# Causal mask of a decoder layer's self scores set by GpSimd after the exponential, small matmuls widened, filler matmuls in TensorE's waits, and new orders

## The chip, the cores and the metric

One NeuronCore of a Trainium2 chip runs the whole kernel. The metric is device time in microseconds from start to end of the execution, as the median of the runs. The engines are named as the profile names them: PE is TensorE, DVE VectorE, ACT ScalarE, POOL GpSimd, SP the queue of SyncE.

## What is computed

A decoder layer on x of shape (4, 256, 256), in fp32, with a context of the same shape:

```python
x = x + rms_norm(self_attention(layernorm(x)) @ w_proj) * norm_w       # 16 heads of 16, 4 key/value heads, rope, causal
x = x + cross_attention(layernorm(x), context)                         # 16 heads of 16, rms-normed q and k, biases
x = x + ffn(layernorm(x))                                              # 8 experts of 176, top 2, and a shared expert of 352
# inside self_attention
scores = jnp.where(causal, scores, jnp.finfo(scores.dtype).min)
attn = softmax(scores)
```

## The kernel before

The four batches are one after the other in each stage, and the stages of different batches are interleaved. In the names of the steps the last number is the batch: `self_s3.1` is the score matmul of head 3 in batch 1. What each engine does, in which order, is written out by hand in `PLAN`, one list of steps for PE, DVE, ACT, POOL and SP each. No engine departs from its list; semaphores make a step wait for its inputs and for the release of its buffers. `BANKS` gives each output of PE one of seven PSUM banks; the eighth, `Y`, collects the sum of the FFN's down products.

Steps of PE for one batch: `ln0_T` (transposes of the normed x, L1068), `qkv` (L1045), `self_T`, `self_Tk` (transposes of the queries and keys that are cut into three bf16 parts, L1100), `self_m` for each of 16 heads (scores with queries on the partitions, only for the row maxima: L1117 adds the mask, L1118 and L1119 the products), `self_nm` (transposes of the maxima, in two halves, L1141), `self_s` (scores again with keys on the partitions and the maximum subtracted by three more rows: L1158 adds the mask, L1160 and L1161 the products), `self_v` (probabilities times values, four heads in one step, each in a strip of 32 columns of the array, L1187), `self_o`, `self_y`, `self_proj`. Then cross attention (`xq`, `x_T`, `x_m`, `x_nm`, `x_s`, `x_v`, `x_o`, `x_y`, `x_proj`, and `ctx_k`, `ctx_v`), which has no mask. Then the FFN in 14 chunks of 128 hidden columns: `F` (gate and up, 12 matmuls, L1045), `D` (down, 6 matmuls, L1264); its router needs `gl` (turns the logits to tokens, L1232), `cpt` (turns the experts' weights, L1240), and `cb` (spreads them over the hidden columns, L1251), six steps a batch. Products of fp32 values are done as three fp32r matmuls of high and low parts.

Around them: DVE reduces each head's maxima (L883 for self, L885 for cross), copies the values out (L902), makes the rope, the norms and the gating (L1010, L1015). ACT takes the exponential of every head out of PSUM into `prob` (L640), which has `PSLOTS = 5` slots that are free again once the `_v` step of their four heads is done; it also casts the high parts. POOL makes the low parts: of the weights (L701, steps `W`, which end before the FFN may start), of q and k (L495, L503), of the maxima (L756 to L762), of the FFN's activations (L741), and multiplies by the experts' weights (L747). `self_v` of group g waits for the exponentials of heads 4g to 4g + 3.

The matmuls that the change widens are `self_nm` and `x_nm` (128 rows, 24 columns of weights), `cpt` (128 rows, 24 columns), `cb` (24 rows) and `gl` (8 rows).

Of the kernel before, what the change touches and what calls it, by code (L numbers as in the profile page):

```python
# [31 lines left out]
PSLOTS = 5  # L32
VW = 32
# [13 lines left out]
        self_m0.1 self_m1.1 self_y.0 self_m2.1 self_m3.1 self_m4.1 self_m5.1 self_m6.1 ln0_T.2 self_proj.0 self_m7.1 self_m8.1 self_m9.1 ctx_k.1
        self_m10.1 self_m11.1 self_nm0.1 qkv0.2 self_m12.1 self_m13.1 qkv1.2 self_m14.1 self_m15.1 self_s0.1 self_s1.1 self_s2.1 self_s3.1 self_s4.1
        self_s5.1 self_s6.1 self_v0.1 self_nm1.1 ln1_T.0 self_s7.1 self_v1.1 xq.0 self_s8.1 self_s9.1 self_s10.1 self_s11.1 self_s12.1 self_s13.1
        self_s14.1 self_s15.1 self_v2.1 x_T0.0 x_T1.0 x_m0.0 x_m1.0 x_m2.0 x_m3.0 x_m4.0 x_m5.0 x_m6.0 x_m7.0 self_v3.1 x_m8.0 x_m9.0 x_m10.0  # L50
# [1286 lines left out]
```

## Time and profile before

| | |
|---|---|
| median of 3 runs | 355.44 us (354.49 to 355.71) |
| profiled execution | 353.3 us, of which the span from first to last instruction is 351.5 us |
| PE busy | 313.4 us, 89% of the span |
| DVE, ACT, POOL busy | 242.0, 194.4, 188.6 us |
| chain that ended last | PE 72%, DVE 15%, ACT 5%, POOL 4% |
| mean granted TensorE clock | 0.983 of full |

The span has two parts. Up to about 107 us attention of the first batches runs with little else to do beside it, and PE waits now and then. From there the FFN's matmuls fill every hole, and PE hardly waits until the last microseconds. A PE row's start is the moment at which its matmul begins to stream; the duration of one matmul includes the time until its last result is written and overlaps that of the next, so the pace of a stream is read from start to start.

### The profile page before, as it was taken

How to read it: one execution, taken by the hardware profiler on the slowest of the kernel's cores; microseconds unless marked ns; L12 is line 12 of the kernel's file. 1: busy time of each engine (PE TensorE's matmuls, PEld its weight loads, DVE VectorE, ACT ScalarE, POOL GpSimd, SP SyncE). 2: the span in 40 equal slices, each digit the busy share in tenths (PEclk: the TensorE clock that was granted, in tenths of full speed). 3: DMA queues.
4: the chain of work that ended last, by engine and by line, in shares of the span. 5: the costliest groups of instructions: out<-in, count | busy, mean ns of one | idle time of the engine just before them, and what ended most of it. 6: DMA issues, size and time to landing. Idle time of an engine off the chain costs nothing.

```text
span 351.5 us, 7938 instructions
## 1 busy us (share of the span) xinstructions
PE 313.4 (89%) x2868; PEld 260.9 (74%) x2868; DVE 242.0 (69%) x644; ACT 194.4 (55%) x434; POOL 188.6 (54%) x325
## 2 busy tenths in 40 slices
PE   1489869739888999999999999999999999999994
PEld 0477558526646878666888899779989779998994
DVE  5359569858966969985694899847797725566232
ACT  3362984668575477366727635594641663443351
POOL 4576988957844732513545525545643225553573
PEclk9999999987998999999999999999999999999999
DMA  7223286435232502002050200006200100000000
GB/s 259 100 80 95 68 191 134 136 126 138 74 31 65 134 2 60 3 4 63 2 121 1 62 3 2 33 0 121 63 2 3 34 0 2 2 0 33 1 2 30
DMA packets 40731, 20.03 MB, mean 57 GB/s; under 512 B 33148, under 2 KB 39004, under 8 KB 40692
## 3 DMA queue, kind: packets, MB, share of 16 engines
q1 hardware_dynamic: 39072, 17.35, 19.9%
q10 hardware_dynamic: 1620, 2.17, 2.0%
q8 instruction: 23, 0.38, 0.5%
q14 instruction: 16, 0.13, 0.1%
HBM read 10.40 MB, written 1.05 MB: 33 GB/s over the span
## 4 chain that ended last, share of the span: by engine, by line
PE 72%; DVE 15%; ACT 5%; POOL 4%; issue 3%; DMA 1%; ACTq 0%; POOLq 0%; DVEq 0%
PE bank L1045 31%; PE bank L1264 11%; PE bank L1187 7%; DVE mx L885 4%; PE bank L1129 3%; PE bank L1100 3%; DVE mx L883 3%; ACT prob L640 3%; PE bank L1068 2%; PE bank L1251 2%; PE bank L1164 2%; PE bank L1158 2%; PE bank L1165 1%; PE bank L1199 1%; PE bank L1117 1%
## 5 line engine op out<-in xcount | busy, mean ns | idle before, releaser
L640 ACT ACTIVATE prob<-bank 128x384 f32<-128x384 f32 (+1 forms) x128 | 61.7, 549 | 31.0 <-PE bank L1165 12.1
L747 POOL TENSOR_TENSOR stage<-stage 128x256 f32<-128x256 f32 x44 | 32.3, 737 | 45.5 <-DVE stage L1015 32.0
L741 POOL TENSOR_TENSOR act_l<-stage,act_h 128x256 fp32r<-128x256 f32 (+1 forms) x56 | 41.3, 746 | 27.7 <-ACT act_h L673 27.6
L1010 DVE SCALAR_TENSOR_TENSOR stage<-stage,bank 128x256 f32<-128x256 f32 (+1 forms) x56 | 23.0, 414 | 31.6 <-ACT stage L659 31.0
L673 ACT CAST act_h<-stage 128x256 fp32r<-128x256 f32 (+1 forms) x56 | 22.7, 408 | 38.1 <-PE bank L1264 22.4
L885 DVE TENSOR_REDUCE mx<-bank 128x2 f32<-128x512 f32 x64 | 39.8, 681 | 2.5 <-PE bank L1129 2.5
L659 ACT ACTIVATE stage<-bank 128x256 f32<-128x256 f32 (+1 forms) x56 | 21.6, 386 | 26.5 <-PE bank L1045 16.8
L1264 PE MATMUL bank<-wd_h,act_h 128*128 128x256 f32 (+1 forms) x112 | 34.1, 304 | 1.6 <-POOL act_l L741 1.6
L1045 PE MATMUL bank<-fT_h,wg_h 128*128 128x256 f32 (+1 forms) x112 | 34.4, 307 | 0.6 <-DVE fT_l L816 0.6
L883 DVE TENSOR_REDUCE mx<-bank 128x3 f32<-128x384 f32 x64 | 32.0, 549 | 2.2 <-PE bank L1119 2.0
L1264 PE MATMUL bank<-wd_l,act_h 128*128 128x256 f32 (+1 forms) x112 | 31.6, 282 | 0.0
L1264 PE MATMUL bank<-wd_h,act_l 128*128 128x256 f32 (+1 forms) x112 | 31.5, 281 | 0.0
L1045 PE MATMUL bank<-fT_l,wg_h 128*128 128x256 f32 (+1 forms) x112 | 31.4, 280 | 0.0
L1045 PE MATMUL bank<-fT_h,wg_l 128*128 128x256 f32 (+1 forms) x112 | 31.4, 280 | 0.0
L1045 PE MATMUL bank<-fT_h,wu_l 128*128 128x256 f32 (+1 forms) x112 | 31.3, 279 | 0.0
L1045 PE MATMUL bank<-fT_h,wu_h 128*128 128x256 f32 (+1 forms) x112 | 31.3, 279 | 0.0
L1045 PE MATMUL bank<-fT_l,wu_h 128*128 128x256 f32 (+1 forms) x112 | 31.2, 278 | 0.0
L902 DVE COPY oT<-bank 128x256 f32<-128x256 f32 x32 | 13.5, 421 | 16.4 <-PE bank L1187 15.8
L1045 PEld LDWEIGHTS bank<-fT_h,wg_h 128*128 128x128 f32 (+1 forms) x112 | 20.9, 187 | 4.6 <-issue 4.0
L1264 PEld LDWEIGHTS bank<-wd_h,act_h 128*128 128x128 f32 (+1 forms) x112 | 21.2, 190 | 3.9 <-ACT act_h L673 2.0
L1015 DVE SCALAR_TENSOR_TENSOR stage<-stage,bank 128x256 f32<-128x256 f32 (+1 forms) x56 | 22.6, 414 | 0.9
L1100 PE MATMUL bank<-identb,stack 128*96 128x128 bf16 x144 | 12.6, 246 | 10.5 <-POOL stack L503 5.8
(182 smaller groups left out, 980.8 us busy)
## 6 DMA issues: line engine op xcount, KB each, us to landing
stage<-in_wg SPq DMA_DIRECT2D x4, 442.0 KB, 3.2
stage<-in_wu SPq DMA_DIRECT2D x4, 440.0 KB, 3.5
stage<-in_wd SPq DMA_DIRECT2D x4, 384.0 KB, 3.2
x_res<-in_x SPq DMA_DIRECT2D x4, 256.0 KB, 7.0
rot<-in_ctxT ACTq DMA_DIRECT2D x4, 256.0 KB, 2.9
out<-x_res SPq DMA_DIRECT2D x4, 256.0 KB, 2.1
rows<-in_rows ACTq DMA_DIRECT2D x1, 896.0 KB, 7.7
stage<-in_w_attn SPq DMA_DIRECT2D x1, 384.0 KB, 3.7
```

The source lines that it names most:

```text
L640: A.activation(prob[:, prob_turn[kind + "_s", b, h], 0:width], banks[kind + "_s", b, h][:, 0:width], ACT.Exp, scale=HD ** -0.5)\
L673: A.copy(act_p[0][0:r, m % 2], act[0:r, m % 2]).then_inc(ah_ready.sem, 1)
L741: L.tensor_tensor(act_p[1][0:r, m % 2], act[0:r, m % 2], act_p[0][0:r, m % 2], ALU.subtract).then_inc(al_ready.sem, 1)
L747: L.tensor_tensor(act[:, n % 2], act[:, n % 2], cb[:, c // 2 % 2, c % 2 * S:(c % 2 + 1) * S], ALU.mult).then_inc(fc_ready.sem, 1)
L883: ins = V.tensor_reduce(mx[:, :, h], ps[:, 0:3 * P].rearrange("p (b k) -> p b k", k=P), AX.X, ALU.max)
L885: ins = V.tensor_reduce(mx[:, 0:TT, h], two(ps[:]), AX.X, ALU.max)
L1010: V.scalar_tensor_tensor(part, part, 1.0, g, ALU.add, ALU.mult).then_inc(fa_ready.sem, 1)
L1015: V.scalar_tensor_tensor(part, part, 0.5, u, ALU.mult, ALU.mult).then_inc(fb_ready.sem, 1)
L1045: ins = e.matmul(out, lhs[i][:, c, lcols], rhs[j][:, c, rcols], start=n == 0, stop=n == len(todo) - 1, skip_group_check=True)
L1100: ins = e.transpose(heads_of(st, b, g)[:, h, tile(t)], stk[:, t, 4 * g + h, :], identb[:])
L1187: ins = e.matmul(o, v, p, start=kt == 0, stop=kt == TT - 1, skip_group_check=True, tile_position=(0, VW * j))
L1264: ins = e.matmul(two(Y[:])[:, t], act_p[ai][0:r, m % 2, tile(t)], wd[wi][0:r, c, :], start=m == 0 and t == 0 and i == 0, stop=m == NCH - 1 ...
```

## The change

- In batches 1 to 3 `self_s` no longer adds the mask by a matmul. ACT takes the exponential of all 384 columns as before, and POOL sets those above the diagonal to zero: a new step `self_k` for each head, an `affine_select` on 128 x 256 elements of `prob`, in place. `self_v` now waits for POOL's step in these batches; the PSUM bank is free after the exponential, as before. Batch 0 keeps its mask matmul, with the operands the other way round (`mask_q` as weights), so `mask_k` is no longer loaded.
- `self_nm`, `x_nm`, `cpt` have 72 columns of weights, `cb` has 72 rows, `gl` has 104 rows; the new ones are zero. Three memsets on POOL at the start zero `sel_exp`, `mp` and `cp`, and the router's load waits for them on ACT's queue. DVE copies 104 rows of logits instead of 8 and 72 instead of 24 of `cpt`; `gate_tanh` of chunk 0 waits for that copy of the logits. `gt` moves into the stage buffer.
- Seven new PE steps `warm0` to `warm6` hold 12, 8, 19, 5, 10, 9 and 8 matmuls of 512 bf16 columns into `Y`, whose results nobody reads: before and after `ln0_T.0`, after `qkv1.0`, before `self_proj.0`, two around `self_v2.1` (the second just before `x_T0.0`), and before `ln0_T.3`. The first waits for a memset of a `prob` slot that is now DVE's first instruction.
- All five lists and the banks are written anew. No step but those named is added or removed on any engine; `values_out` can run on ACT too, but no list of ACT has it. The keys of batch 0 are now turned before its queries; the context of batch 3 is loaded and used earlier; more heads stand in a row without FFN work between.

```diff
+WIDE = 72
...
-        ln0_T.0 qkv0.0 qkv1.0 self_T0.0 self_T1.0 self_Tk.0 self_T2.0 self_T3.0 self_m0.0 self_m1.0 self_m2.0 self_m3.0 self_m4.0 self_m5.0 ln0_T.1
...
+        warm0.0 ln0_T.0 warm1.0 qkv0.0 qkv1.0 warm2.0 self_Tk.0 self_T0.0 self_T1.0 self_T2.0 self_m0.0 self_m1.0 self_T3.0 self_m2.0 self_m3.0
...
+        self_m11.1 ctx_k.1 self_m12.1 self_m13.1 self_m14.1 self_nm0.1 self_y.0 self_m15.1 warm3.0 self_proj.0 ln0_T.2 self_s0.1 self_s1.1 self_s2.1
...
+        self_s12.1 self_v1.1 self_s13.1 self_s14.1 self_s15.1 warm4.0 self_v2.1 warm5.0 x_T0.0 x_T1.0 x_m0.0 x_m1.0 x_m2.0 x_m3.0 self_v3.1 x_m4.0
...
+WARM = (12, 8, 19, 5, 10, 9, 8,)
+WARM_FIRST = 3
...
-        sel_exp = sb("sel_exp", [3 * E, NEC, P], BF16)
+        sel_exp = sb("sel_exp", [WIDE, NEC, P], BF16)
...
-        mp = sb("mp", [P, 2, TT, 3, NH // 2], BF16)
+        mp_wide = sb("mp", [P, 2, TT, WIDE], BF16)
+        mp = mp_wide[:, :, :, 0:3 * NH // 2].rearrange("p a t (r h) -> p a t r h", r=3)
...
+        selected = [b for name, number, b in tokens("gpsimd") if name == "self_k" and number == 0]
+        exp_taken = sem("exp_taken")
+
+        def taken(b, k):
+            return (exp_taken, selected.index(b) * NH + k) if b in selected else exp_ready["self"](b, k)
...
+                e.wait_ge(wide_zero, 3)
+                for dst, name in ((sel_exp[0:3 * E], "sel_exp"), (iota_e[:], "iota_e")):
+                    e.dma_start(dst, a[name]).then_inc(sel_loaded, 16)
...
-                e.wait_ge(*banks.ready("F", b, n))
+                if n == 0:
+                    e.wait_ge(*lgT_ready(b, 1))
+                else:
+                    e.wait_ge(*banks.ready("F", b, n))
...
+            def causal(b, h):
+                e.wait_ge(*taken(b, h + 1))
+                diagonal = prob[:, prob_turn["self_s", b, h], 0:3 * P].rearrange("p (c q) -> p c q", q=P)[:, 0:3:2]
+                L.affine_select(diagonal, diagonal, pattern=[[0, 2], [1, P]], base=0, channel_multiplier=-1, compare_op=ALU.is_ge, fill=0.0)\
+                    .then_inc(exp_ready["self"].sem, 1)
...
+            for wide in (sel_exp, mp_wide, cp_wide):
+                L.memset(wide[:].bitcast(F32), 0.0).then_inc(wide_zero, 1)
...
+            V.memset(prob[:, 0], 0.0).then_inc(warm_ready, 1)
...
-                        ins = e.matmul(ps[:, tile(t)], mp[:, half, t].rearrange("p r h -> p (r h)"), identb[:], start=True, stop=True,
+                        ins = e.matmul(ps[:, tile(t)], mp_wide[:, half, t], identb[:], start=True, stop=True,
...
-                        e.matmul(diagonal(ps), identb[:], mask_k[:].unsqueeze(1).to_broadcast([P, 2, P]),
-                                 start=True, stop=False, skip_group_check=True)
-                        e.matmul(ps[:, 0:S], kT[:, 0:P], qT, start=False, stop=False, skip_group_check=True)
-                        ins = e.matmul(ps[:, S:S + P], kT[:, P:S], qT[:, P:S], start=False, stop=True, skip_group_check=True)
+                        first = b in selected
+                        if not first:
+                            e.matmul(diagonal(ps), mask_q[:], identb[:].unsqueeze(1).to_broadcast([P, 2, P]),
+                                     start=True, stop=False, skip_group_check=True)
+                        e.matmul(ps[:, 0:S], kT[:, 0:P], qT, start=first, stop=first, skip_group_check=True)
+                        ins = e.matmul(ps[:, S:S + P], kT[:, P:S], qT[:, P:S], start=first, stop=True, skip_group_check=True)
...
-                    ins = e.matmul(banks["gl", b, 0][:, t * E:(t + 1) * E], lgT[FLAST:FLAST + E, tile(t)],
-                                   ident[FLAST:FLAST + E, FLAST:FLAST + E], start=True, stop=True, skip_group_check=True)
+                    ins = e.matmul(banks["gl", b, 0][:, t * E:(t + 1) * E], lgT[0:FLAST + E, tile(t)],
+                                   ident[0:FLAST + E, FLAST:FLAST + E], start=True, stop=True, skip_group_check=True)
...
+            def warm(b, n):
+
+                if n == 0:
+                    e.wait_ge(warm_ready, 1)
+                nothing = prob[:, 0].bitcast(BF16)
+                lhs, rhs = (nothing[:, 0:P], nothing[:, 0:2 * S]) if n < WARM_FIRST else (identb[:], identb[:].unsqueeze(1).to_broadcast([P, 4, P]))
+                for _ in range(WARM[n]):
+                    e.matmul(Y[:], lhs, rhs, start=True, stop=True, skip_group_check=True)
```

## Rows read from the trace of the kernel before

**Rows 1.** Page: PE's busy time, share and instructions.

```profile
PE 313.4 (89%) x2868; PEld 260.9 (74%) x2868; DVE 242.0 (69%) x644; ACT 194.4 (55%) x434; POOL 188.6 (54%) x325
```

**Rows 2.** Stages: us, each engine's busy time and instructions, granted clock, DMA.

```profile
0.00:23.00 23.00, 9.30 (x58) 8.41 (x59) 9.46 (x27) 8.45 (x14) 12.05 (x28) 1.00 0.48 159
23.00:62.00 39.00, 33.70 (x331) 26.39 (x328) 31.79 (x76) 24.79 (x51) 31.87 (x51) 1.00 0.48 116
62.00:79.00 17.00, 10.21 (x114) 6.89 (x114) 12.35 (x35) 12.12 (x28) 12.62 (x21) 0.94 0.44 134
79.00:107.00 28.00, 23.59 (x230) 15.93 (x234) 21.97 (x45) 20.54 (x42) 18.98 (x36) 0.91 0.37 82
107.00:160.00 53.00, 50.75 (x492) 40.06 (x484) 45.75 (x127) 31.95 (x73) 20.79 (x42) 0.97 0.18 42
160.00:345.00 185.00, 184.19 (x1642) 161.74 (x1642) 119.96 (x336) 96.16 (x227) 90.29 (x148) 1.00 0.11 26
345.00:351.50 6.50, 1.66 (x12) 1.49 (x12) 0.69 (x1) 0.41 (x1) 2.04 (x3) 0.89 0.12 40
```

**Rows 3.** Groups of instructions on PE: busy us, mean ns, idle before, releaser.

```profile
L1158 PE MATMUL bank<-mask_k,identb 128*128 128x256 bf16 x64 | 17.7, 277 | 2.1 <-ACT prob L640 0.6 <-DVE mx L883 0.6 <-DVE oT L902 0.5
...
L1251 PE MATMUL bank<-stage,sel_exp 24*128 24x256 bf16 x44 | 8.4, 273 | 0.4 <-DVE stage L1001 0.4
...
L1141 PE MATMUL bank<-identb,mp 128*24 128x128 bf16 x32 | 4.5, 222 | 0.0
...
L1232 PE MATMUL bank<-ident,stage 8*128 8x8 f32 x16 | 2.4, 256 | 0.0
L1240 PE MATMUL bank<-identb,cp 128*24 128x128 bf16 x8 | 1.1, 223 | 0.0
```

**Rows 4.** Timeline of PE, two of three score matmuls of a head.

```profile
71.22 0.27 PE L1158 MATMUL bank<-mask_k,identb 128*128 128x256 bf16 x1
71.34 0.27 PE L1160 MATMUL bank<-QT,KT_s 99*128 99x256 bf16 x1
```

**Rows 5.** Timeline of PE around one transpose of maxima in the FFN's stream.

```profile
267.93 0.28 PE L1045 MATMUL bank<-fT_h,wu_l 128*128 128x256 f32 x1
268.13 0.28 PE L1141 MATMUL bank<-identb,mp 128*24 128x128 bf16 x2
268.34 0.38 PE L1045 MATMUL bank<-fT_h,wg_h 128*128 128x256 f32 x1
268.56 0.28 PE L1045 MATMUL bank<-fT_l,wg_h 128*128 128x256 f32 x1
```

**Rows 6.** Timeline of PE: first products, first and later transposes.

```profile
10.23 0.52 PE L1045 MATMUL bank<-wqkv_h,xT_l 128*128 128x384 f32 x1
10.55 0.52 PE L1045 MATMUL bank<-wqkv_h,xT_h 128*128 128x384 f32 x1
...
19.00 1.30 PE L1100 MATMUL bank<-identb,stack 128*96 128x128 bf16 x10 [5.36 <-POOL stack L503]
...
94.17 0.62 PE L1100 MATMUL bank<-identb,stack 128*96 128x128 bf16 x8 [0.27 <-DVE mx L885]
```

**Rows 7.** One-microsecond windows of PE: busy time, granted clock, DMA.

```profile
83.00:84.00 1.00, 1.00 (x8) 0.59 0.20 38
...
108.00:109.00 1.00, 1.00 (x7) 0.50 0.05 12
```

**Rows 8.** Groups on POOL: busy us, mean ns, idle before, releaser.

```profile
L747 POOL TENSOR_TENSOR stage<-stage 128x256 f32<-128x256 f32 x44 | 32.3, 737 | 45.5 <-DVE stage L1015 32.0 <-ACT stage L666 13.4
...
L756 POOL CAST mp<-mx 128x16 bf16<-128x16 f32 x16 | 3.5, 218 | 24.4 <-DVE mx L890 11.9 <-DVE mx L885 11.4 <-PE bank L1165 0.9
...
L771 POOL MEMSET KT_s<- 3x512 f32 x1 | 0.5, 519 | 0.1
```

**Rows 9.** Timeline of POOL: its first wait after its constants.

```profile
5.05 0.19 POOL L715 TENSOR_TENSOR ve<-mv,small 128x2 f32<-128x2 f32 x1 [3.41 <-DVE mv L799]
```

**Rows 10.** Groups: value products of self attention, and their wait.

```profile
L1187 PE MATMUL bank<-prob,V_s 128*17 128x256 f32 (+1 forms) x256 | 13.5, 329 | 3.2 <-ACT prob L640 3.2
```

More of the change, by code:

```diff
@@ L47 @@
[L47 to L50, printed above, removed]
@@ L63 @@
-        self_v2.3 D7.0 D8.0 F12.0 self_v3.3 F13.0 x_T0.2 self_o0.3 x_T1.2 ln2_T.1 x_m0.2 self_o1.3 cb5.0 D9.0 x_m1.2 x_m2.2 x_m3.2 D10.0 x_m4.2 x_m5.2
-        x_m6.2 self_y.3 D11.0 x_m7.2 D12.0 x_m8.2 x_m9.2 F0.1 self_proj.3 x_nm0.2 F1.1 x_m10.2 x_m11.2 x_m12.2 x_m13.2 F2.1 x_m14.2 F3.1 x_s0.2
-        x_m15.2 x_s1.2 D13.0 x_s2.2 x_s3.2 x_s4.2 gl.1 ctx_v.2 x_nm1.2 D0.1 x_s5.2 x_s6.2 x_v0.2 D1.1 ctx_k.3 x_s7.2 x_s8.2 x_s9.2 D2.1 x_s10.2
-        x_s11.2 x_s12.2 x_v1.2 x_s13.2 ln1_T.3 x_s14.2 cpt.1 x_s15.2 x_v2.2 cb0.1 F4.1 F5.1 x_v3.2 xq.3 x_o0.2 x_o1.2 D3.1 D4.1 cb1.1 x_y.2 F6.1 F7.1
@@ L67 @@
-        x_proj.2 D5.1 cb2.1 F8.1 D6.1 F9.1 D7.1 cb3.1 F10.1 F11.1 x_T0.3 D8.1 x_T1.3 x_m0.3 D9.1 x_m1.3 x_m2.3 x_m3.3 x_m4.3 x_m5.3 cb4.1 F12.1 F13.1
-        ln2_T.2 x_m6.3 x_m7.3 x_m8.3 x_m9.3 D10.1 x_m10.3 x_m11.3 cb5.1 D11.1 F0.2 F1.2 F2.2 x_nm0.3 F3.2 x_m12.3 x_m13.3 x_m14.3 D12.1 x_m15.3 D13.1
-        x_s0.3 x_s1.3 gl.2 ctx_v.3 x_nm1.3 x_s2.3 x_s3.3 D0.2 x_s4.3 x_s5.3 x_s6.3 x_s7.3 x_v0.3 D1.2 x_s8.3 x_s9.3 x_s10.3 x_s11.3 x_s12.3 x_v1.3
-        x_s13.3 D2.2 x_s14.3 x_s15.3 cpt.2 x_v2.3 cb0.2 F4.2 F5.2 x_v3.3 cb1.2 F6.2 F7.2 x_o0.3 x_o1.3 D3.2 D4.2 x_y.3 cb2.2 F8.2 F9.2 x_proj.3 D5.2
@@ new lines @@
+        F8.1 x_m4.3 F9.1 x_m5.3 D7.1 x_m6.3 F10.1 x_m7.3 x_m8.3 F11.1 x_m9.3 x_m10.3 x_m11.3 F12.1 x_m12.3 x_nm0.3 D8.1 D9.1 x_m13.3 x_m14.3 F13.1
+        x_m15.3 ln2_T.2 x_s0.3 x_s1.3 D10.1 x_s2.3 x_s3.3 x_s4.3 x_s5.3 x_nm1.3 D11.1 x_s6.3 x_s7.3 x_v0.3 F0.2 x_s8.3 x_s9.3 x_s10.3 x_s11.3 x_s12.3
+        x_v1.3 D12.1 x_s13.3 x_s14.3 x_s15.3 D13.1 x_v2.3 gl.2 F1.2 D0.2 x_v3.3 F2.2 x_o0.3 x_o1.3 cpt.2 F3.2 cb0.2 x_y.3 cb1.2 cb2.2 cb3.2 cb4.2
+        cb5.2 F4.2 x_proj.3 F5.2 F6.2 D1.2 D2.2 F7.2 D3.2 D4.2 F8.2 F9.2 F10.2 F11.2 F12.2 F13.2 ln2_T.3 D5.2 D6.2 F0.3 D7.2 D8.2 gl.3 F1.3 F2.3 D9.2
@@ L488, in move, with values_out, step @@
             return step
+        def values_out(kind, copy, e):
+            def step(b, g):
+                e.wait_ge(*banks.ready(kind + "_v", b, g))
+                copy(oT[:, g], banks[kind + "_v", b, g][:, 0:S]).then_inc(oT_ready[kind].sem, 1)
+            return step
         def rest(which, e, engine):
@@ L640, in step @@
                     A.activation(prob[:, prob_turn[kind + "_s", b, h], 0:width], banks[kind + "_s", b, h][:, 0:width], ACT.Exp, scale=HD ** -0.5)\
-                        .then_inc(exp_ready[kind].sem, 1)
+                        .then_inc(taken(b, 0)[0] if kind == "self" else exp_ready[kind].sem, 1)
                 return step
@@ L690, in _ @@
                 "self_s": exponential("self", S + P), "x_s": exponential("x", 2 * S), "self_y": y_high("self"), "x_y": y_high("x"),
+                "self_v": values_out("self", A.copy, e), "x_v": values_out("x", A.copy, e),
                 "F": gate_tanh, "cb": weights_of_tokens, "A": act_high, "gexp": router_exp})
```

235 lines of the change are left out of this document (120 added, 115 removed).

## The prediction

> **What bounds the kernel now.** I read the page first: PE is busy for 313.4 of 351.5 us, the other engines for 55 to 69% of the span [rows 1]. Then the table by stage, which says where PE's 38.1 idle microseconds lie [rows 2]: 13.7 before 23 us, 5.3 in 23 to 62, 6.8 in 62 to 79, 4.4 in 79 to 107, 2.3 in 107 to 160, 0.8 in the 185 us to 345, and 4.8 at the end. The reader is to see two regimes. From 160 us on PE is the bound and nothing else is: it is busy for 184.2 of 185 us, DVE for 120, ACT for 96, POOL for 90 [rows 2]. A microsecond of PE work taken away there is a microsecond of the kernel. In 107 to 160 PE is busy for 50.8 of 53 us but DVE for 45.8 as well, so most of a saving passes. Before 107 us chains through several engines set the pace, and a PE saving counts only where it lies on such a chain.
>
> The third view is the timeline of PE, read from start to start, for what one small operation costs the stream. The fourth is the granted clock in short windows.
>
> **Mask matmuls.** The change takes 48 of the 64 mask matmuls away [rows 3]. The next matmul starts 0.12 us after one of them, 0.11 on average over a head [rows 4]. Each of batches 0 to 3 has its 16 in another stage: 23 to 62, 62 to 79, 107 to 160, and after 160 us. Batch 3: 16 x 0.11 = 1.8 us, all of it on the bound. Batch 2: 1.8, of which I take 1.5. Batch 1: 1.8, in a stage where PE idles 6.8 of 17 us [rows 2]; I take 0.5. Sum 3.8, bounds 2 and 5.3. Batch 0's turned operands cost nothing: the same columns stream.
>
> **Widened matmuls.** In the FFN's stream the matmul after a normal one starts 0.12 us later. Around a pair of maxima transposes the starts are 267.93, 268.13, 268.34 and 268.56 [rows 5]: 0.20 before them where 0.12 is usual, 0.21 for a pair that streams 2 x 128 columns (0.11 at the pace of rows 4), 0.22 after the first FFN matmul. That is 0.63 us where 0.35 would do, so up to 0.28 is lost per visit. Matmuls with 99 rows stand among those with 128 without such a gap [rows 4], so it belongs to narrow operands. A first fp32r matmul behind a bf16 one has its own delay, which stays, some 0.08; so I take 0.2 per visit. Visits: 16 of the maxima (pairs, 32 matmuls), 4 of `cpt`, 4 of `gl`, and 21 of `cb` (24 steps, of which some stand together) [rows 3]. By stage: 33 after 160 us, 5 in 107 to 160, 7 before. So 6.6 + 1.0 + 0.3 = 7.9 us. Bounds: nothing, if the gap is bound to something that a wider operand doesn't change, and 45 x 0.28 = 12.6. No wide form of these operations is in the trace; the value is that of the 99-row neighbour. The Trainium skill (TensorEngine Tiling (Array Packing), Tiling Modes) says that changing the tiling mode drains TensorE, and lists modes of 32 and 64 rows or columns; by that rule 72 is no narrow mode and the whole gap would go. The value steps keep their 17 columns and their gaps.
>
> DVE's copies have as many columns as before and run over partitions in parallel: nothing. The tanh of chunk 0 waits for one DVE copy of some 0.4 us, four times, on ACT; nothing is late on PE, which has other chunks and heads to do meanwhile.
>
> **Clock.** In the first products 384 columns take 0.32 us, the 1.2 GHz level, though the record says 1.00; the first ten transposes last 1.30 us where eight later ones last 0.62 [rows 6]. The granted clock is half until nearly 84 us, and half again at 108 [rows 7]; the stages' means give how long: 2 us before 79, 5.0 after it, and 3.2 in the stage from 107 (twice the missing 0.06, 0.09 and 0.03 of 17, 28 and 53 us) [rows 2]. Before all these stretches PE had idled. The fillers stand exactly there. At the start: 12 products save 0.16 each, 1.9 us; the 24 transposes before the first maxima save 0.055 each, 1.3; `ln0_T.0` and its neighbours some 0.3, less what a filler delays. The row maxima of DVE follow directly, so I take 3.3 us for the chain. At 79 us: 16 transposes, 0.9, and the first products, 1.1 together; later DVE's maxima set the pace. At 108 us: 3.2 us at half level are 1.6 lost, of which 1.3 passes. Sum 5.7; bounds 2 and 7.
>
> **What the fillers cost.** 71 matmuls of 512 columns are 71 x 0.213 = 15.2 us at 2.4 GHz (two mask matmuls' columns each), and twice that at 1.2. `warm0`, 12 x 0.43 = 5.1 us, and `warm1` lie in the 13.7 idle us before 23 us [rows 2], if DVE's memset comes first; `warm2`, 4.1 us, fits a wait of 5.36 [rows 6]; `warm4` and `warm5`, 4.1 us, stand in the 62 to 79 stage with 6.8 idle; `warm6`, 1.7 us, in a stage with 4.4 [rows 2]. I cost them at nothing; if that cover is gone, they delay PE by their own length, and I keep 4 us for it in the range.
>
> **POOL's selects.** 48 new instructions on 256 elements per partition. The trace has none. Nearest rows: a tensor_tensor with two inputs of the same size takes 0.74 us, a memset of 512 elements 0.52 and a cast of 16 elements 0.22 [rows 8]. So 0.3 to 0.75 us each from rows of elementwise work; with one input I take 0.5, 24 us in all. In batch 1 POOL is busy for 12.6 of 17 us [rows 2]; 8 more make 20.6, but the rest of the weights' low parts, queued among the selects, can slide: the stages to 160 us leave POOL 9 and 32 us. Queued behind a select that waits for its exponential are the q and k low parts of the next batch, `ln1s`, `bias`, `self_neg` and the FFN's `A` and `M`; DVE and PE wait for those. And `self_v` now comes a select later, some 0.6 us with the semaphore, 12 times. PE waited 3.2 us for exponentials before these steps [rows 10]. Later heads stand between most of them and cover it; I take 1.5 us of 12 x 0.6 = 7.2. Bounds 0 and 7.
>
> The three memsets fill some 920 words per partition, about 0.9 us at the row of rows 8, and POOL has 3.41 us free there [rows 9]. The router's load behind them on ACT's queue has only later loads behind it: nothing. One load less: nothing, it is behind the first x.
>
> **New orders.** The end keeps its shape (`F12.3 F13.3 D10.3` to `D13.3`), so the last 4.8 idle us stay. In the middle there is almost no wait left to win after 107 us. Between 23 and 107 there are 16.5, and the lists could win or lose some of them; I take 0, bounds -5 and +5.
>
> **Sum.** 3.8 + 7.9 + 5.7 - 1.5 = 15.9 us. The profiled execution took 353.3, so 337.4. The median of the runs is 2.1 above it (355.44), which I carry over: 339.5 us.
>
> **Rivals.**
> 1. The narrow gap isn't due to width, or fillers run on after their wait has ended. 7.9 us don't come, or 4 to 8 us are added: 344 to 348 us. For it: no row shows a 72-column form. Against it: 96 and 99 rows show no gap.
> 2. The lists win idle time as well: 4.4 of the 16.5 us in 23 to 107 and the full 0.28 per visit (3.6 more): about 331.5 us. For it: every step's neighbours changed. Against it: DVE and POOL are busy for 68 to 82% of these stages [rows 2].
> 3. Slower, by one mechanism: POOL can't keep up with the selects. The sixteen of a batch then set the pace of its self scores, and what is queued behind them on POOL is late. In batch 1 the fixed POOL work of that stage is about 4.7 us beside the weights (12.6 less some 8 of them), and with p per select the stage needs 4.7 + 16p of its 17 us. At p = 2 that is 20 us more; batches 2 and 3 have cover and might lose 5. 25 against a gain of 17.4 gives 363 us. It decides from about p = 1.6. For it: POOL's rows are the longest per element of all engines. Against it: the nearest row is 0.74 [rows 8]. The Trainium skill (GPSIMD Engine Reference, section 3.1) puts data-dependent branching at some 12 cycles per element; by that, 256 elements would take 2.6 us as an estimate from that page at its 1.2 GHz, which is this rival. Whether a select by position branches for each element no row tells.
> 4. No change within 0.3% (about what a measurement of this kernel can tell): p near 1.5, or rivals 1 and lost waits together. 354.4 to 356.5 us.
>
> **How the numbers follow.** Forecast as summed, 333 to 344: 0.6. Rival 1 and part of POOL's delay, 344 to 354: 0.2. Rival 2, below 333: 0.1. Rival 4: 0.03. Rival 3: 0.07. The first three are faster: 0.9. The range leaves out the lowest of rival 2 and the last two: 331 to 348 us.
>
> **What would show it.** In the changed trace: starts around a pair of maxima transposes in the FFN's stream that sum to 0.43 instead of 0.63; 16 mask matmuls; the first products 0.16 us apart; a granted clock of 1.00 at x's first transposes and no PE idle stretch over 2 us after the start; PE idle before `self_v` of 3 to 6 us, released by POOL's select; a select of 0.3 to 0.75 us; about 165 to 170 us for what follows the stage that ends at 160 now. Wrong if a select takes over 1 us, if the maxima's starts stay at 0.63, or if PE's idle time from 107 us on grows by more than 3 us.

## The result and the profile after

The changed kernel takes 346.27 us (median of 6 runs, 344.76 to 348.08) against 355.57 us (354.49 to 356.94) of the kernel before on the same chip: ratio 0.9741, 95% interval 0.9701 to 0.9781, faster by 9.3 us. The forecast was 339.5 us, a gain of 15.9. The profiled execution took 345.25 us, its span 343.5. Of all kernels below, one execution of the one with the mask on TensorE everywhere fell in a slower state of the chip (350.96 us) and is left out of its median.

From the profile page of the changed kernel, its busy line, and the shares by engine of the chain that ended last:

```profile
PE 314.3 (92%) x2890; PEld 260.8 (76%) x2891; DVE 245.7 (72%) x645; ACT 193.6 (56%) x434; POOL 207.1 (60%) x376
...
PE 55%; DVE 23%; POOL 9%; DMA 5%; ACT 4%; issue 3%; SPq 1%; ACTq 0%; POOLq 0%; DVEq 0%
```

PE is as busy as before [rows 1], but that includes the fillers. The groups of instructions on PE that the change touches (busy us, mean ns, idle before, releaser), the counterpart of [rows 3]:

```profile
L1310 PE MATMUL bank<-prob 128*128 128x512 bf16 x38 | 10.7, 436 | 1.6 <-DVE prob L1059 1.5
L1310 PE MATMUL bank<-identb 128*128 128x512 bf16 x32 | 7.6, 379 | 0.0
L1286 PE MATMUL bank<-stage,sel_exp 72*128 72x256 bf16 x44 | 7.2, 275 | 0.0
L1175 PE MATMUL bank<-identb,mp 128*72 128x128 bf16 x32 | 4.6, 226 | 0.9 <-POOL mp L796 0.7 <-issue 0.2
L1194 PE MATMUL bank<-identb,mask_q 128*128 128x256 bf16 x16 | 4.4, 275 | 0.5 <-ACT prob L664 0.2
```

The fillers are 18.3 us of PE's 314.3. Without them PE's work is 296.1 us, 17.3 less than the 313.4 before; the forecast's three gains on PE sum to 17.4. But the part of the span in which PE did no work that counts rose from 38.1 us to 343.5 - 296.1 = 47.4: in this pair of executions 9.3 us of what was saved on PE came back as time without work that counts. The same stages as in [rows 2] (us, each engine's busy time and instructions, granted clock, DMA):

```profile
0.00:23.00 23.00, 17.15 (x108) 10.04 (x110) 11.70 (x31) 8.86 (x15) 13.07 (x31) 1.00 0.47 154
23.00:62.00 39.00, 34.28 (x329) 26.50 (x327) 32.94 (x83) 26.05 (x56) 31.65 (x57) 0.97 0.49 126
62.00:79.00 17.00, 13.31 (x113) 7.49 (x112) 12.15 (x26) 10.93 (x27) 16.66 (x27) 0.96 0.38 91
79.00:107.00 28.00, 22.61 (x222) 15.46 (x222) 21.47 (x43) 17.82 (x36) 19.66 (x39) 0.94 0.41 88
107.00:160.00 53.00, 49.69 (x506) 39.26 (x500) 46.01 (x130) 34.38 (x77) 27.19 (x60) 1.00 0.25 47
160.00:337.00 177.00, 175.63 (x1614) 160.57 (x1610) 120.72 (x335) 94.87 (x226) 96.79 (x164) 1.00 0.12 27
```

From 160 us on PE is still the bound (175.6 of 177 us), and next to nothing is lost there. The waits are earlier. Up to 160 us PE was busy for 127.6 us before and is busy for 137.0 - 18.3 = 118.7 us now, and yet it is hardly further: the first matmul of `F0.0` starts at 131.1 us where it was 132.4. From there to the end it is 212.4 us instead of 219.1. So of the 8.0 us of span the part before `F0.0` gave 1.2 and the part behind it 6.7.

That mark splits all the kernels below, too. The lists behind `F0.0` are the same in the changed kernel and in four of its variants (without any fillers, with one move in DVE's list, with one on SP, with both), and there the time from `F0.0` to the end is 212.2 to 212.5 us. So a difference behind `F0.0` can be read from single executions to a few tenths, while one ahead of it can't: the time of `F0.0` itself depends on when the loads of the start land (below). PE's own view of what it waited for, summed over the run (engine and line waited for: us in total, times, longest):

```profile
PE bank L1102 <- DVE xn L845: 4.4, 4, 1.6
PE bank L1079 <- DVE xT_l L853: 3.6, 4, 1.5
PE bank L1161 <- DMA QT<-stack: 3.2, 1, 3.2
PE bank L1136 <- DVE stack L526: 1.8, 1, 1.8
```

The prediction priced none of the last three. POOL's select is not among them: it costs PE almost nothing (group on POOL, and the value products of self attention on PE, the counterpart of [rows 10]):

```profile
L780 POOL TENSOR_SCALAR_AFFINE_SELECT prob<-prob 128x256 f32<-128x256 f32 x48 | 19.1, 421 | 5.1 <-ACT prob L664 4.9
...
L1223 PE MATMUL bank<-prob,V_s 128*17 128x256 f32 (+1 forms) x256 | 13.5, 329 | 0.8 <-ACT prob L664 0.5 <-POOL prob L780 0.2
```

The starts around a pair of maxima transposes in the FFN's stream (timeline of PE; before: [rows 5]):

```profile
187.32 0.28 PE L1079 MATMUL bank<-fT_h,wu_l 128*128 128x256 f32 x1
187.43 0.27 PE L1175 MATMUL bank<-identb,mp 128*72 128x128 bf16 x2
187.52 0.36 PE L1299 MATMUL bank<-wd_h,act_h 128*128 128x256 f32 x1
187.72 0.29 PE L1299 MATMUL bank<-wd_l,act_h 128*128 128x256 f32 x1
```

From 187.32 to 187.72 is 0.40 us where it was 0.63, and the starts are 0.11 us apart ahead of the pair and 0.09 from it to the next matmul. What stays is the 0.20 behind the first fp32r matmul.

**The start.** The first products (timeline of PE) are at 2.4 GHz, 0.17 us apart, but begin at 11.58 us where they began at 9.46:

```profile
11.58 0.41 PE L1079 MATMUL bank<-wqkv_h,xT_h 128*128 128x384 f32 x1 [1.53 <-DVE xT_l L853]
11.84 0.34 PE L1079 MATMUL bank<-wqkv_l,xT_h 128*128 128x384 f32 x1
12.01 0.34 PE L1079 MATMUL bank<-wqkv_h,xT_l 128*128 128x384 f32 x1
```

They wait for `xT_l`, which DVE makes late. Timeline of DVE and POOL:

```profile
6.12 1.49 DVE L845 TENSOR_SCALAR xn<-x_res,mv,rstd 128x256 f32<-128x256 f32 x2 [1.18 <-POOL rstd L745]
6.47 2.00 POOL L729 TENSOR_TENSOR wqkv_l<-stage,wqkv_h 128x384 fp32r<-128x384 f32 x2 [0.39 <-ACT wqkv_h L587]
...
9.82 0.75 DVE L832 BATCH_NORM_STATS2 bn<-x_res 128x6 f32<-128x256 f32 x2 [2.21 <-DMA x_res<-in_x]
...
10.78 0.66 DVE L853 TENSOR_TENSOR xT_l<-bank,xT_h 128x512 fp32r<-128x512 f32 x1
```

DVE's list has the statistics of batch 1 (`ln0s.1`) ahead of batch 0's `xT_l` (`ln0_T.0`). They wait for the second x, which landed late enough to hold DVE for 2.21 us, and `xT_l` stands behind them. The kernel before has the same order, but in its profiled execution these statistics waited for 0.65 us only, and `xT_l` began at 8.62. That is the exception: in all thirteen other profiles they start at 9.5 to 11.5 us, also in kernels with the lists of before. The line of before, and that of the kernel with the lists of before and wide matmuls (first experiment):

```profile
7.45 0.76 DVE L795 BATCH_NORM_STATS2 bn<-x_res 128x6 f32<-128x256 f32 x2 [0.65 <-DMA x_res<-in_x]
```

```profile
9.98 0.75 DVE L824 BATCH_NORM_STATS2 bn<-x_res 128x6 f32<-128x256 f32 x2 [2.43 <-DMA x_res<-in_x]
```

So this loss isn't one of the new orders. Whether it comes with the change (all thirteen have one load less than before) or from one execution to the next isn't shown, as the kernel before has one profile only.

**At 80 us.** The scores of batch 0's cross attention wait for a transpose by DMA (timeline of SP, then of PE):

```profile
78.69 1.26 SPq L573 DMA_TRANSPOSE QT<-stack  x1
80.00 0.58 SPq L546 DMA_DIRECT2D stage<-in_wd  x1
80.62 1.24 SPq L573 DMA_TRANSPOSE QT<-stack  x1
```

```profile
86.60 0.61 PE L1161 MATMUL bank<-KT_x,QT 96*128 96x256 bf16 x4 [3.16 <-DMA QT<-stack]
```

SP's list now puts a weight load of 384 KB (`W14`) between the two transposes `x_D1.0` and `x_D3.0`; before, they stood together. The second lands 5.9 us after its issue at 80.62; before, the two took 2.8 us (median) to landing. SP before:

```profile
78.19 2.61 SPq L550 DMA_TRANSPOSE QT<-stack  x2
```

### The profile page after: what moved, and what is told of

The parts are those of the page before. It is cut to its first block, busy times and chain, and to the rows that moved or that the text cites. A ratio compares the mean times of both kernels' runs of the same rounds, so it can differ in the third digit from the quotient of the medians.

```text
span 343.5 us, 8037 instructions
## 1 busy us (share of the span) xinstructions
PE 314.3 (92%) x2890; PEld 260.8 (76%) x2891; DVE 245.7 (72%) x645; ACT 193.6 (56%) x434; POOL 207.1 (60%) x376
## 4 chain that ended last, share of the span: by engine, by line
PE 55%; DVE 23%; POOL 9%; DMA 5%; ACT 4%; issue 3%; SPq 1%; ACTq 0%; POOLq 0%; DVEq 0%
PE bank L1079 24%; PE bank L1299 8%; PE bank L1223 5%; DVE mx L922 4%; DVE mx L920 4%; DVE xn L845 2%; PE bank L1136 2%; DMA x_res<-in_x 2%; PE bank L1161 2%; PE bank L1102 2%; DMA QT<-stack 2%; ACT prob L664 2%; PE bank L1286 2%; PE bank L1235 2%; PE bank L1200 1%
## 5 line engine op out<-in xcount | busy, mean ns | idle before, releaser
L664 ACT ACTIVATE prob<-bank 128x384 f32<-128x384 f32 (+1 forms) x128 | 61.2, 550 | 16.7 <-PE bank L1223 7.6
L1043 DVE SCALAR_TENSOR_TENSOR stage<-stage,bank 128x256 f32<-128x256 f32 (+1 forms) x56 | 23.2, 414 | 27.2 <-ACT stage L686 27.1
L922 DVE TENSOR_REDUCE mx<-bank 128x2 f32<-128x512 f32 x64 | 40.7, 678 | 1.8 <-PE bank L1161 1.6
L1048 DVE SCALAR_TENSOR_TENSOR stage<-stage,bank 128x256 f32<-128x256 f32 (+1 forms) x56 | 23.1, 415 | 1.1
L1161 PE MATMUL bank<-KT_x,QT 96*128 96x256 bf16 x128 | 19.8, 280 | 3.7 <-DMA QT<-stack 3.2
L780 POOL TENSOR_SCALAR_AFFINE_SELECT prob<-prob 128x256 f32<-128x256 f32 x48 | 19.1, 421 | 5.1 <-ACT prob L664 4.9
```

Of the source, the lines that this page charges most:

```text
L664: A.activation(prob[:, prob_turn[kind + "_s", b, h], 0:width], banks[kind + "_s", b, h][:, 0:width], ACT.Exp, scale=HD ** -0.5)\
L922: ins = V.tensor_reduce(mx[:, 0:TT, h], two(ps[:]), AX.X, ALU.max)
L1043: V.scalar_tensor_tensor(part, part, 1.0, g, ALU.add, ALU.mult).then_inc(fa_ready.sem, 1)
L1048: V.scalar_tensor_tensor(part, part, 0.5, u, ALU.mult, ALU.mult).then_inc(fb_ready.sem, 1)
L1161: ins = e.matmul(banks["x_m", b, h][:, t * S:(t + 1) * S], QT[0:SW, h, tile(t)], KT_x[0:SW, h, :], start=True, stop=True, skip_group_check ...
```

## The experiments

Each was timed in 5 rounds against the kernel before, whose medians were 355.8 to 356.0 us. The theory: widths, fillers and mask are each worth about what PE's work says, and what is missing is lost at two places of the lists, those just shown. Rivals: one of the three edits gives less than its price, or costs something by itself.

**Widening alone**, with lists and banks as before, mask by TensorE, no fillers:

```diff
-PLAN, BANKS of the changed kernel
+PLAN, BANKS of the kernel before
-            V.memset(prob[:, 0], 0.0).then_inc(warm_ready, 1)
```

> The kernel before with its own orders, and of the change only the widened matmuls (and the turned mask operands, which cost the same). Theory: the gap around narrow operands goes and each visit saves 0.2 us where TensorE is the bound, so 6 to 8 us less than the kernel before, about 348 us. Rival 1 (other engines take the time back): under 2 us less, about 354 us.

350.42 us (349.71 to 351.16), ratio 0.9847 (0.9821 to 0.9874): 5.5 us. PE's busy time fell from 313.4 to 308.0, by 5.4, although its mean granted clock was lower in this execution (0.966 against 0.983). Every list is that of before, so the two can be compared step by step: from `F0.0` to the end 213.5 us instead of 219.1, 5.6 less for 37 of the visits, and from `F7.0` 172.4 instead of 178.5, 6.1 less for 29 of them, 0.21 each. The second figure is the firmer one: the fillers-only kernel below, which has the same steps there, also takes 172.4 from `F7.0` on, but 214.7 from `F0.0`. Where PE is the bound the price of a visit passes whole. The 8 visits ahead of `F0.0` can't be read from this pair, as it starts 3.4 us later here (135.7 against 132.4), 2.3 of them already at the first products (11.74 against 9.46).

**The changed kernel without its fillers**:

```diff
-        warm0.0 ln0_T.0 warm1.0 qkv0.0 qkv1.0 warm2.0 self_Tk.0
+        ln0_T.0 qkv0.0 qkv1.0 self_Tk.0
...
-warm3.0, warm4.0, warm5.0, warm6.0
```

> The changed kernel without its seven filler steps. Theory: the clock is low again in the first products and transposes and after the waits near 60 to 85 us and 107 us, and some 2 to 3 us of that show, 348 to 350 us. Rival: chains through the other engines set the pace there and nothing shows, within 0.7 us of the changed kernel (346.3). Second rival: the fillers ran over their waits and cost more than they brought, under 345 us.

348.97 us (347.16 to 349.5), ratio 0.9798 (0.9768 to 0.9828): the fillers are worth 2.7 us, with an uncertainty of nearly 2. Stages 62 to 79 and 79 to 107 us of this kernel (columns as above):

```profile
62.00:79.00 17.00, 12.96 (x103) 9.33 (x105) 11.02 (x30) 10.31 (x25) 14.03 (x28) 0.80 0.54 146
79.00:107.00 28.00, 22.24 (x198) 15.26 (x194) 23.41 (x42) 18.89 (x38) 21.46 (x38) 0.76 0.30 77
```

The granted clock is 0.80 and 0.76 there, where it is 0.96 and 0.94 with fillers. So they do hold the clock. From `F0.0` to the end this kernel takes 212.5 us, as with fillers, so all of the gain lies ahead of it. What they win is less than the missing clock would say. That these stages wait for DVE in any case (busy for 23.4 of 28 us) is the likely reason and wasn't tried by itself. From 107 to 160 us the granted clock is 1.00 here too, without any filler.

**The changed kernel with the mask on TensorE everywhere**, no selects:

```diff
-self_k0.1 to self_k15.3 in the list of gpsimd
```

> The changed kernel with the mask added by TensorE in all batches and no select on GpSimd. Theory: 48 x 0.11 us of TensorE work come back, two thirds of it where TensorE is the bound, 3 to 4 us more than the changed kernel, about 350 us. Rival: the selects cost in queueing on GpSimd as much as they bring, within 1 us of 346.3, or less.

348.41 us (345.75 to 348.93), ratio 0.9781 (0.9742 to 0.9819). The move of the mask is worth 2.1 us, uncertain by 2. PE's busy time is 319.9 us here and 314.3 in the changed kernel: 5.6 us less work for 48 matmuls, 0.117 each. From `F0.0` to the end it is 214.1 us against 212.4: the 16 of batch 3, which stand there, bring 1.7 of their 1.9 us. The other 32 bring what is left of 2.1, nothing that can be told from zero.

**The changed kernel with narrow matmuls again**:

```diff
-mp_wide[:, half, t], identb[:]
+mp[:, half, t].rearrange("p r h -> p (r h)"), identb[:]
...
-lgT[0:FLAST + E, tile(t)], ident[0:FLAST + E, FLAST:FLAST + E]
+lgT[FLAST:FLAST + E, tile(t)], ident[FLAST:FLAST + E, FLAST:FLAST + E]
...
-sel_exp[:, i, :], cpT
+sel_exp[0:3 * E, i, :], cpT
```

> The changed kernel with the small matmuls narrow again (24 columns, 24 rows, 8 rows). Theory: 38 to 45 visits of 0.2 us come back, 7 to 8 us more than the changed kernel, about 354 us. Rival: other engines hide it in this order, under 3 us more.

349.36 us (349.01 to 351.19), ratio 0.9827 (0.9797 to 0.9856): 3.1 us. The timeline of PE around a pair of maxima transposes:

```profile
189.98 0.28 PE L1079 MATMUL bank<-fT_h,wu_l 128*128 128x256 f32 x1
190.18 0.28 PE L1175 MATMUL bank<-identb,mp 128*24 128x128 bf16 x2
190.39 0.39 PE L1299 MATMUL bank<-wd_h,act_h 128*128 128x256 f32 x1
190.62 0.28 PE L1299 MATMUL bank<-wd_l,act_h 128*128 128x256 f32 x1
```

0.64 us with 24 columns, 0.40 with 72, in the same lists and at the same place: the gap belongs to the width. PE's work is 321.3 us with narrow and 314.3 with wide operands, 7.0 less. In the new lists the 24 `cb` steps stand in 14 groups where they stood in 21, so there are 38 visits and not 45, 0.18 us each. From `F0.0` to the end the narrow kernel takes 216.9 us against 212.4: 4.5 us for 30 visits. The medians differ by 3.1, uncertain by 2, which doesn't contradict that; what the 8 visits ahead of `F0.0` are worth isn't measured.

**Selects and fillers in the lists of before.** The lists and banks of before, widening, the 48 selects put in by hand where POOL's list has room, and the fillers at their places:

```diff
+        ln1s.0 self_k0.1
+        self_neg1.1 self_k1.1 self_k2.1 self_k3.1 self_k4.1 qkv0.2 self_k5.1 self_k6.1
...
+        xq.1 self_k13.2 self_k14.2 self_k15.2
...
+        A8.0 self_k13.3 self_k14.3 self_k15.3
```

> The kernel before with its own five lists and banks, plus everything else of the change: wide matmuls, the selects put into GpSimd's list where the exponentials stood in time, and the seven fillers at their places. Theory (the new orders are worth nothing or little, the gain is TensorE's lighter work): 345 to 349 us. Rival (the new orders are what lets the selects and fillers pay): 350 us or more. Second rival (the new orders lose): under 345 us.

356.32 us (353.14 to 358.18), ratio 1.0025 (0.9995 to 1.0056). The same edits give nothing there, 10.0 us less than in the new lists. What differs is the lists and, with them, the places of the selects. It left open which of the two edits loses what widening wins, and two more kernels split it.

**Selects only**, and **fillers only**, in the lists of before, both with the widening (their edits are those of the kernel above, with the `warm` steps or the `self_k` steps left out):

> Lists and banks of the kernel before, widened matmuls and POOL's selects, no fillers. Beside it: widening alone took 350.4 us, widening with selects and fillers together 356.3. If the selects, put in among POOL's other steps by hand, are what costs there (24 low parts and FFN steps of POOL come later), 354 to 357 us, with PE waiting in 107 to 160 us. If the fillers are what costs, 348 to 351 us, since 48 mask matmuls less should still save 1 to 3 us.

> Lists and banks of the kernel before, widened matmuls and the fillers, mask by TensorE everywhere. If the selects cost the 6 us that the two together lose against widening alone (350.4 us), this takes 347 to 350 us, as the fillers were worth 2.7 us in the changed kernel. If the fillers outlast the waits of these lists, 353 to 356 us.

With selects only 360.21 us (357.85 to 361.69), ratio 1.0121 (1.0087 to 1.0154): 9.8 us slower than widening alone. With fillers only 350.14 us (347.66 to 352.41), ratio 0.9828 (0.9792 to 0.9863): 0.3 us better than without, which is no difference. So it is the selects: with them alone `F0.0` starts at 141.6 us instead of 135.7, and from there to the end it is 216.0 instead of 213.5. What PE waited for with selects only, in total, and its value products:

```profile
PE bank L1218 <- POOL prob L776: 10.6, 8, 1.9
...
L1218 PE MATMUL bank<-prob,V_s 128*17 128x256 f32 (+1 forms) x256 | 14.2, 341 | 12.5 <-POOL prob L776 10.6 <-ACT prob L660 1.9
```

POOL's select takes 0.415 us there and 0.421 in the changed kernel. The duration is the same; PE waits 10.6 us for it in one and 0.2 in the other. The difference is where the selects stand in POOL's list, and which heads stand between a select and its `self_v`. The places in the two kernels with selects in the lists of before are mine; they show what careless ones cost, and not that the old lists allow no better.

The fillers-only kernel also gives a cleaner price of the new lists. It differs from the changed kernel with the mask on TensorE everywhere in lists and banks alone: 350.14 against 348.41 us, 1.7 us, uncertain by 2. So without selects the new orders are worth little, near the forecast's nothing; the rest of the 10.0 us is the selects, 2.1 won in the new lists and 6.2 lost at my places in the old ones.

**The two places.** DVE's statistics behind `xT_l`; SP's two transposes together; both:

```diff
 vector
-ln0s.1 ... ln0_T.0
+ln0_T.0 ln0s.1
 sync
-x_D1.0 W14.0 x_D3.0
+x_D1.0 x_D3.0 W14.0
```

> The changed kernel with one step moved in VectorE's list: the statistics of batch 1's first norm behind the low part of batch 0's transposed x, so that VectorE doesn't wait for the second x there. Theory: in the profile the first products then start near 9.5 to 10 us instead of 11.6, the chain of the first 20 us is up to 1.8 us shorter, 345 to 346 us. Rival: the second x lands that late in that one execution only, or the time is given back before 107 us: no change from 346.3.

> The changed kernel with one step moved on SyncE: both DMA transposes of the cross queries of batch 0 ahead of the load of a weight piece, as in the kernel before. Theory: the second transpose lands 1 to 3 us earlier, TensorE's wait of 3.2 us at 86.6 us shrinks to under 1 us, and the kernel gains 1 to 2 us, 344.5 to 345.5. Rival: VectorE's maxima behind it or the later weights set the pace: no change.

> Both moves together. Theory: their gains add, 343 to 345 us. Rival: nothing adds, 346.3.

DVE's move: 343.28 us (341.41 to 345.59), ratio 0.9657 (0.9612 to 0.9702), 3.0 us better than the changed kernel. SP's move: 344.58 us (343.13 to 345.24), ratio 0.9693 (0.9655 to 0.9731), 1.7 us better, which alone is inside the uncertainty of 2. Both: 342.01 us (341.42 to 344.39), ratio 0.9644 (0.9605 to 0.9683), 4.3 us better than the change (3.5 by the ratios) and the best version found. In the kernel with DVE's move the timeline of the start reads:

```profile
6.10 0.74 DVE L840 TENSOR_SCALAR xn<-x_res,mv,rstd 128x256 f32<-128x256 f32 x2 [1.18 <-POOL rstd L740]
6.50 2.14 POOL L724 TENSOR_TENSOR wqkv_l<-stage,wqkv_h 128x384 fp32r<-128x384 f32 x2 [0.44 <-ACT wqkv_h L582]
...
8.20 0.69 DVE L848 TENSOR_TENSOR xT_l<-bank,xT_h 128x512 fp32r<-128x512 f32 x1 [1.37 <-ACT xT_h L618]
...
9.04 0.41 PE L1074 MATMUL bank<-wqkv_h,xT_h 128*128 128x384 f32 x1
```

The first products start at 9.04 us instead of 11.58. But this profile doesn't show the 3.0 us: it is that of the slowest of the six executions (345.59 us). DVE waits for the second x behind `xT_l` now, until 11.54 us, and the first mask matmul of the maxima comes at 21.09 us instead of 21.30. With both moves it comes at 19.96, and `F0.0` at 127.3 us instead of 131.1; DMA doesn't hold the scores of batch 0's cross attention any more, there or with SP's move alone. With SP's move alone `F0.0` comes at 130.8. So the wait is gone as the theory says, and its worth in time is only known within the uncertainty.

**The start's fillers**, in the kernel with both moves, without `warm0` to `warm2`:

```diff
-        warm0.0 ln0_T.0 warm1.0 qkv0.0 qkv1.0 warm2.0
+        ln0_T.0 qkv0.0 qkv1.0
```

> The changed kernel with both moves (342.0 us), without the first three filler steps (39 matmuls before, behind and after the first transposes), the other four kept. The prediction's start term of 3.3 us as it stands: 345 us or more, with the first products 0.32 us apart. If the chain of the start is set by DVE and DMA, so that the faster TensorE only waits more, 342 to 343 us.

344.12 us (343.16 to 345.77), ratio 0.9668 (0.9645 to 0.9692): 2.1 us by the medians and 0.9 by the ratios, uncertain by some 1.6, where the start term was 3.3. The first mask matmul of the maxima comes at 22.04 us instead of 19.96.

**Each select twice**, in the kernel with both moves:

```diff
                 e.wait_ge(*taken(b, h + 1))
+                L.affine_select(diagonal, ...).then_inc(once, 1)
+                e.wait_ge(once, selected.index(b) * NH + h + 1)
                 L.affine_select(diagonal, ...).then_inc(exp_ready["self"].sem, 1)
```

> The changed kernel with both moves (342.0 us), each of the 48 selects made twice, the second behind the first: 0.42 us and a wait more each, some 22 us more work of POOL, the same result. If the selects have cover in these lists, as the prediction had it, 343 to 346 us. If POOL's selects already pace the self scores (the prediction's third rival, here with a price of about 1 us a head), 348 us or more, most of it in 62 to 79 us.

354.49 us (352.53 to 356.27), ratio 0.9962 (0.9936 to 0.9988): 12.5 us more than with one. Groups of the selects on POOL and the value products on PE:

```profile
L776 POOL TENSOR_SCALAR_AFFINE_SELECT prob<-prob 128x256 f32<-128x256 f32 x48 | 20.9, 436 | 2.2 <-ACT prob L660 2.2
L778 POOL TENSOR_SCALAR_AFFINE_SELECT prob<-prob 128x256 f32<-128x256 f32 x48 | 20.3, 422 | 3.3
...
L1221 PE MATMUL bank<-prob,V_s 128*17 128x256 f32 (+1 forms) x256 | 13.5, 329 | 7.4 <-POOL prob L778 6.9 <-ACT prob L660 0.5
...
62.00:79.00 17.00, 11.40 (x93) 7.16 (x93) 6.85 (x15) 8.76 (x20) 16.08 (x33) 0.80 0.24 70
```

POOL is busy for 227.3 of 351.4 us, 65%, and still 20.3 us more work of it cost 12.5. The last row is the stage 62 to 79 us: POOL is busy for 16.1 of 17 us, DVE for 6.9 and PE for 11.4. POOL is nearly full there, and is so in the changed kernel already (16.7 of 17). But the loss isn't in that stage alone: `F0.0` starts at 134.0 us instead of 127.3, and from there to the end it is 217.4 us instead of 212.4. These 5.0 us are the price of batch 3's 16 second selects, in a part where POOL is busy for little more than half of the time (97.0 of 177 us from 160 on).

## Why the forecast was right in direction and too high in size

The gains by part, in us; each measured one is a difference of two medians. An interval is some 0.4% to either side of a ratio, so a difference is uncertain by about 0.4% x 1.4 x 355 = 2 us:

| part | forecast | taken from the changed kernel | added to the lists of before |
|---|---|---|---|
| mask off TensorE, selects on POOL | 3.8 - 1.5 = 2.3 | 2.1 | -9.8 (-6.2 beside fillers) |
| widening | 7.9 | 3.1 | 5.5 |
| fillers (clock) | 5.7 | 2.7 | 0.3 |
| lists and banks | 0 | | 1.7 (mask on TensorE in both), 10.0 (selects in both) |
| whole | 15.9 | 9.3 | nothing measurable (ratio 1.0025, without the new lists) |

The three parts sum to 7.9 of the 9.3 when each is taken from the changed kernel. One edit after the other, from before to after, the medians are 355.96, 350.42 (widening), 350.14 (fillers), 348.41 (new lists) and 346.27 us (mask). The ratios, each against the runs of before beside it, give somewhat other sizes: 1.4 for the mask, 3.1 for the widening, 2.0 for the fillers.

**Mask.** The price of a mask matmul, 0.11, held: 5.6 us of PE's work went against 5.3 (48 x 0.11). That the net gain, 2.1, is so near the forecast's 2.3 is luck: two steps are off and cancel. The wait for the selects, sized at 1.5 us, measured 0.2 (the sign of 3 to 6 us of idle time before `self_v` didn't come, it is 0.8), and of the work 3.8 us were to pass where about 2.3 did. The select, sized at 0.5, takes 0.42.

**Select, and the third rival.** The Trainium skill (GPSIMD Engine Reference, section 3.1) puts data-dependent branching at some 12 cycles per element; a select by position does not pay that here: 0.42 us for 256 elements per partition is 1.6 ns each. The rival did not come, but its threshold was the weakest number of the prediction. It was to decide from 1.6 us a head. With two selects, 0.436 + 0.422 and the wait between them, so about 0.9 us, almost the whole gain is gone (0.4% left). What failed is the step that books POOL's work in a stage against its length (4.7 + 16p of 17 us, and cover for batches 2 and 3). By it p = 0.9 costs 2 us in batch 1 and next to nothing elsewhere; measured are 6.7 us ahead of `F0.0` and 5.0 behind it in batch 3 alone, where POOL had nearly half of its time free. What counts is what stands behind each select in POOL's list, and not the sum of a stage.

**Widening.** The price per visit held: 0.23 us from the starts against 0.2, and 0.21 in time over the last 29 visits of the old lists. The Trainium skill (TensorEngine Tiling (Array Packing), Tiling Modes) has a drain at a change of tiling mode; the trace agrees, with 0.40 us around a pair of 72 columns where 24 columns take 0.63 and 0.64. It also passed where PE is the bound: 5.6 us behind `F0.0` in the old lists (37 visits), 4.5 in the new ones (30 visits). The term of 7.9 was too high for the changed kernel because its visits were counted in the lists of before, where `cb` stands in 21 groups; the new lists have 14. By the forecast's own price 38 visits are 7.6 us of work, and 7.0 were saved. What the 8 visits ahead of `F0.0` are worth no run shows.

**Clock.** 5.7 us were forecast and 2.7 measured; what failed is the share that was to pass. At the start 3.3 us were forecast; all of PE's work there ran at the full clock, and the first mask matmul of the maxima came at 21.30 us instead of 22.86, 1.6 earlier (2.1 between the two kernels with both moves). PE waits in that chain for DVE's `xT_l` (1.53 us) and for POOL's low parts (0.55 and 0.61 us), so part of what its clock saves becomes wait. At 79 us the 16 transposes did last 1.09 us instead of 1.94, but the clock fell elsewhere: it was at the 1.2 GHz level from about 60 to 63 us, where it was full before, and from 87 to 90, behind the wait of 3.16 us. No wait over 2 us was to be left after the start, and this one was. It isn't needed for the low clock, though: with SP's move it is gone and the clock is 0.50 in 83 to 85 us, with both moves in 80 to 82. At 108 us the forecast's 1.3 was no gain of the fillers: the granted clock from 107 to 160 us is 1.00 with them and without them in the new lists, and 0.90 with them in the old ones. That the fillers cost nothing themselves wasn't tried apart from what they give; the 2.7 us of all seven is the net.

**New orders.** "I take 0" is near the 1.7 us measured without selects, and leaves out that the price of the selects depends on the lists: 2.1 us won in the new ones, 6.2 and 9.8 lost at my places in the old ones. Of the two places only one is a new order, `x_D1.0 W14.0 x_D3.0` in SP's list, which alone is worth 1.7 us within an uncertainty of 2. The other, `ln0s.1` ahead of `ln0_T.0` in DVE's, was there before, and harmless in that one profile because the second x had landed at 7.45; whether the 3.0 us of moving it were lost by the change, or are there to win in the kernel before as well, stays open. "One load less: nothing" also missed something: ACT's queue has seven DMA issues instead of eight ahead of its table load, which starts at 4.27 us instead of 4.67; the cast of the first weights follows at 5.56 instead of 5.96, and POOL's low part of them, at 6.47 instead of 6.87, now meets `xn` on DVE (below). `ln0_T.0` starts at 7.67 us instead of 6.85. Why the second x lands later wasn't tried; it isn't the fillers (DVE waits 3.48 us for it in the kernel without them) and not the lists (2.43 us with those of before).

**The split.** By its own terms the prediction had about 7.5 us before 160 us (0.5 + 1.5 + 1.3 + 5.7 less 1.5) and 8.4 after (1.8 + 6.6). Measured in the profiled executions: 1.2 ahead of `F0.0` and 6.7 behind it. The second half is the bound as it was described: 1.7 us of mask and 4.5 of widening, each shown by itself, are 6.2 of the 6.7. The first half is where chains set the pace, as the prediction says itself, and where its clock term should have been cut. One of its signs contradicts its own sum: what follows the stage that ends at 160 us was to take about 165 to 170 us, but 191.5 - 8.4 is 183; from `F0.0` on it fell by 6.7, from 219.1 to 212.4. Both moves together bring 4.3 us (3.5 by the ratios); what of the 2.5 us between 342.0 and the forecast's 339.5 is size of terms and what is further waits of the lists stays open.

## What to carry to other kernels

Price a removed instruction from the pace of its neighbours, and it will be near; but count the places where it stands in the new order and not in the old one (38 and not 45 here). Whether the price passes is a second question, to be asked per stage: where PE is the bound it passed (0.21 us a visit), and where chains through other engines set the pace little of it could be measured. An operation moved to a half idle engine is paid for by its place in that engine's list and not by its duration: the same 0.42 us select cost 0.2 us of PE's waits at one set of places and 10.6 at another. Find a step behind which the compared kernels have the same lists, and read the difference from there: it repeats within 0.3 us when the medians of whole runs are uncertain by 2. And look at a second profile before a late load is put down to the change; the one profile of before was the exception here. In lists written by hand, read what stands between two steps of one chain in each queue (a load between two transposes, statistics of the next batch ahead of this batch's operand).
